# Triangular inverses by block doubling: one inverse in a packed column order in place of an inverse and its transpose

### What is the reference?

```python
def step(S, inp):
    qt, kt, vt, gt, bt = inp
    S = S * jnp.exp(gt)[..., None, None]
    kv = jnp.einsum('bhk,bhkv->bhv', kt, S)
    delta = (vt - kv) * bt[..., None]
    S = S + jnp.einsum('bhk,bhv->bhkv', kt, delta)
    o = jnp.einsum('bhk,bhkv->bhv', qt, S)
    return (S, o)
...
_, o = jax.lax.scan(step, S0, xs)
```

### What was edited?

Only one inverse, `X`, is kept. Its columns lie in an order in which the first (z = 0) and the second (z = 1) blocks of each pair of all four heads of a half fill two matrices of 128 columns each; every three levels the columns are put in a new order (`next_columns`). A's columns are copied to the same two orders (`low_order` by ScalarE, `high_order` by GpSimd). In each of the six levels both halves' products with A come first (two matmuls of 128 columns a half), then the transposes of the z = 1 columns of both halves (two a half), then the products of the two. ScalarE copies all transposes, VectorE masks and subtracts. The 32- and 64-row tiles go, and so do the copies of X by VectorE and the memsets of `steps`. The second half of the z projection moves ahead of both halves' first transposes, which now have A as input. The value transposes move to levels 5 and 6, their scaling from ScalarE to VectorE. The end is W times X, then the values. The masks (832 columns) come in a DMA of their own in place of 320 columns of the early tables. Some semaphores are merged.

```diff
-V_LEVELS = (4, 5)
+V_LEVELS = (5, 6)
...
+        def level_columns(t, b, lv, z):
+            t = t[:, 512 * b:512 * b + 512]
+            if lv % 3 == 1:
+                return t.rearrange("p (f z i) -> p f z i", f=2, z=2)[:, :, z, :]
+            if lv % 3 == 2:
+                return t.rearrange("p (z i f) -> p z f i", f=2, z=2)[:, z, :, :]
+            return t.rearrange("p (i f z) -> p z f i", f=2, z=2)[:, z, :, :]
...
+            sp.dma_start(level_sb, levels).then_inc(s["tables_in"], 16)
... GpSimd
-            for i in range(2):
-                nc.gpsimd.memset(steps[i], 0.0).then_inc(s["steps_zeroed"], 1)
...
+                if b == 1:
+                    pool.wait_ge(s["n2_done"], 2)
+                    for i in range(2):
+                        pool.wait_ge(s["aw_done"], 4 * i + 4)
+                        nc.gpsimd.tensor_copy(high_order(AL[1], i), AW[:, 4 * i:4 * i + 4, 0, :].rearrange("p h (z l) -> p h z l", z=2))\
+                            .then_inc(s["al_high"], 1)
... TensorE
+            project_z(1)
             pe.wait_ge(s["raw_v"], 2)
             for b in range(2):
-                pe.wait_ge(s["y_init"], b + 1)
-                transposes([(bank[3 + b][:, k * P:(k + 1) * P], Y[:, 4 * b + k, :]) for k in range(4)], s["x_T"])
-                if b == 0:
-                    project_z(1)
+                pe.wait_ge(s["aw_done"], 4 * b + 4)
+                transposes([(bank[3 + b][:, k * P:(k + 1) * P], AW[:, 4 * b + k, 0, :]) for k in range(4)], s["an_T"])
...
             for lv in range(1, LEVELS):
+                state, pairs = level_state(lv)
                 for b in range(2):
...
+                    pe.wait_ge(s["x_done"], 2 * (lv - 1) + b + 1)
+                    for f in range(2):
+                        last = nc.tensor.matmul(bank[0 if b == 0 else 7][:, f * P:(f + 1) * P],
+                                                level_columns(pairs, b, lv, 1)[:, f, :], level_columns(state, b, lv, 0)[:, f, :], start=True, stop=True)
                     last.then_inc(s["t_mm"], 1)
+                for b in range(2):
+                    transposes([(bank[3 + b][:, f * P:(f + 1) * P], level_columns(state, b, lv, 1)[:, f, :]) for f in range(2)], s["xt_T"])
                 for b in range(2):
                     pe.wait_ge(s["t_done"], 2 * (lv - 1) + b + 1)
+                    pe.wait_ge(s["xt_done"], 2 * (lv - 1) + b + 1)
+                    for g in (2 * b, 2 * b + 1):
+                        last = nc.tensor.matmul(bank[1 + b][:, g % 2 * P:(g % 2 + 1) * P], XT2[:, g, :], Tm[:, g, :], start=True, stop=True)
+                    last.then_inc(s["xx_mm"], 1)
+                if lv in V_LEVELS:
+                    value_transposes(V_LEVELS.index(lv))
... ScalarE
+            for b in range(2):
+                act.wait_ge(s["aw_done"], 4 * b + 4)
+                nc.scalar.activation(low_order(AL[0], b), AW[:, 4 * b:4 * b + 4, 0, :].rearrange("p h (m l) -> p h m l", l=8), ACT.Copy)\
+                    .then_inc(s["al_low"], 1)
+            silu_v(0)
+            copy_xt(1)
+            silu_z(0)
+            copy_xt(2)
+            silu_z(1)
+            copy_xt(3)
+            keep_columns(3)
+            copy_xt(4)
+            silu_v(1)
...
+            nc.scalar.activation(s_("kn"), s_("n2", HK, 2 * HK), ACT.Sqrt, bias=s_("eps", 2, 3)).then_inc(s["kn_done"], 1)
+            copy_xt(5)
+            copy_xt(6)
+            keep_columns(6)
... VectorE, one level
+                for b in range(2):
+                    dve.wait_ge(s["t_mm"], 2 * (lv - 1) + b + 1)
+                    V.tensor_tensor(Tm[:, 2 * b:2 * b + 2, :], bank[0 if b == 0 else 7][:, 0:2 * P].rearrange("p (g c) -> p g c", c=P), mask,
+                                    ALU.mult).then_inc(s["t_done"], 1)
+                for b in range(2):
+                    dve.wait_ge(s["xx_mm"], 2 * (lv - 1) + b + 1)
...
+                    V.tensor_tensor(new, old, step, ALU.subtract).then_inc(s["x_done"], 1)
+                if lv in V_LEVELS:
+                    values(V_LEVELS.index(lv))
```

More of the change, by code:

```diff
@@ L25 @@
 CHANNELS = (1, 0, 2, 3)
-BLOCK_LEVEL = 5
-V_LEVELS = (4, 5)
+V_LEVELS = (5, 6)
 HIDDEN_BANKS = ((3, 4), (5, 6), (0, 7))
@@ L51 @@
     ("wq", DC * D), ("wkT", DC * D), ("wv", DC * D),
-    ("tri", P), ("strict", P), ("m0", P // 2),
-    ("masks", 64 * (BLOCK_LEVEL - 1)), ("iota", E), ("ones", 1),
+    ("tri", P), ("strict", P), ("iota", E), ("ones", 1),
     ("conv_w", 4 * NCH), ("gate_norm", 1),
     ("rb1", FC), ("b1", E * FC), ("dt_bias", HV), ("rb2", E)])
+LEVELS_N = P // 2 + P * (LEVELS - 1)
 EARLY_CUTS = (0, EARLY["wq"][0], EARLY["wv"][0], EARLY_N)
@@ L68, with perceiver @@
 assert RING * DC * GK <= W_SLOTS * EXPERT_N
-def perceiver(nc, early, late, experts, ctx, ctx_T, bv, b2, out):
+def perceiver(nc, early, levels, late, experts, ctx, ctx_T, bv, b2, out):
     with ExitStack() as stack:
@@ L118, in perceiver @@
         strict = early_at("strict")
-        m0 = early_at("m0")
-        masks = early_at("masks").rearrange("p (l c) -> p l c", c=64)
+        level_sb = R2[:, 4352:4352 + LEVELS_N]
+        first_mask = level_sb[:, 0:P // 2]
+        pair_masks = level_sb[:, P // 2:LEVELS_N].rearrange("p (l c) -> p l c", c=P)
         ones = early_at("ones")
@@ L148, in perceiver @@
         gstrict = R1[:, 3072:4096].rearrange("p (h t) -> p h t", h=HV)
-        X = R1[:, 4096:5120].rearrange("p (h t) -> p h t", h=HV)
-        Y = R1[:, 5120:6144].rearrange("p (h t) -> p h t", h=HV)
+        XT2 = R1[:, 5120:5632].rearrange("p (g t) -> p g t", t=P)
+        Tm = R1[:, 5632:6144].rearrange("p (g t) -> p g t", t=P)
+        XL = [R1[:, 4096:5120], R2[:, 6144:7168], R1[:, 4096:5120]]
+        AL = [R1[:, 2048:3072], R2[:, 2048:3072]]
+        X = XL[2].rearrange("p (h t) -> p h t", h=HV)
         Bv = R1[:, 6144:7168].rearrange("p (h t) -> p h t", h=HV)
@@ L154, in perceiver @@
         zs = R2[:, 3072:4096].rearrange("p (h t) -> p h t", h=HV)
-        steps = [R2[:, 4096 + 1024 * i:5120 + 1024 * i].rearrange("p (h t) -> p h t", h=HV) for i in range(2)]
-        delta = R2[:, 6144:7168].rearrange("p (h t) -> p h t", h=HV)
+        Z = R2[:, 6144:7168].rearrange("p (h t) -> p h t", h=HV)
         core = R2[:, 7168:8192].rearrange("p (h t) -> p h t", h=HV)
@@ L210, in perceiver @@
         ctxT_in = [sem(f"ctxT_in{r}") for r in range(RING)]
-        x_done = [sem(f"x_done{r}") for r in range(2)]
         w1_in = [sem(f"w1_in{r}") for r in range(SLOTS)]
@@ L216, in half, with next_columns, low_order, high_order @@
             return t[:, c * P:(c + 1) * P]
-        def block_pairs(bs):
-            return [(slice(r, r + bs), slice(r + bs, r + 2 * bs)) for r in range(0, P, 2 * bs)]
+        def level_columns(t, b, lv, z):
[5 more added lines that the diff above has]
+            return t.rearrange("p (i f z) -> p z f i", f=2, z=2)[:, z, :, :]
+        def next_columns(t, b, z):
+            return t[:, 512 * b:512 * b + 512].rearrange("p (c f z i) -> p z f i c", c=2, f=2, z=2)[:, z, :, :, :]
+        def low_order(t, b):
+            return t[:, 512 * b:512 * b + 512].rearrange("p (l h m) -> p h m l", l=8, h=4)
+        def high_order(t, b):
+            return t[:, 512 * b:512 * b + 512].rearrange("p (l h z) -> p h z l", l=64, h=4)
+        def level_state(lv):
+            return XL[(lv - 1) // 3], AL[(lv - 1) // 3]
+        def split(t):
+            return t.rearrange("p f (i c) -> p f i c", c=2)
         def slot_full(e):
@@ L338, in _ @@
             pool.wait_ge(s["early_in"], 16)
[L339 to L342 removed]
+            for b in range(2):
+                nc.gpsimd.tensor_copy(low_order(XL[0], b), ident.rearrange("p (a m l) -> p a m l", a=1, l=8).to_broadcast([P, 4, 16, 8]))\
+                    .then_inc(s["x_ident"], 1)
             pool.wait_ge(s["tables_in"], 16)
@@ L365, in _ @@
                         pool.wait_ge(s["conv_v"] if d == 3 else s["pool_chain"], b + 1 if d == 3 else 6 * b + 2 * d + 1)
-            for lv in range(3, LEVELS):
-                pool.wait_ge(s["ty_mm"], 2 * (lv - 2))
-                nc.gpsimd.memset(steps[lv % 2], 0.0).then_inc(s["steps_zeroed"], 1)
             for e in range(E):
@@ L562, in _, with value_transposes @@
             pe.wait_ge(s["n2_read"], 1)
+            def value_transposes(b):
+                pe.wait_ge(s["zs_done"], 2)
+                pe.wait_ge(s["silu_done"], 3 + b)
+                transposes([(bank[5 + b][:, k * P:(k + 1) * P], qkvT[:, 2 * HK + 4 * b + k, :]) for k in range(4)], s["vT_done"])
             for lv in range(1, LEVELS):
-                bs = 2 ** lv
+                state, pairs = level_state(lv)
                 for b in range(2):
                     if lv == 1:
[L568 to L579, removed]
@@ new lines, in _ @@
+                        pe.wait_ge(s["al_low"], b + 1)
+                    if lv == 4:
+                        pe.wait_ge(s["al_high"], b + 1)
+                        pe.wait_ge(s["xc_done"], b + 1)
```

(148 more changed lines are left out.)

30 lines of the change are left out of this document (14 added, 16 removed).

### What did one profiled run look like?

One profiled execution on the slowest core, in us unless ns is written; L12 is line 12 of the kernel. 1 busy time (PEld: TensorE's weight loads), 2 busy tenths in 40 slices (PEclk: granted clock), 3 DMA queues, 4 the chain that ended last, 5 costly groups with the idle time before them and its releaser, 6 DMA issues.

```text
span 248.7 us, 4375 instructions
## 1 busy us (share of the span) xinstructions
PE 233.7 (94%) x1657; PEld 196.8 (79%) x1657; DVE 139.7 (56%) x320; ACT 131.1 (53%) x245; POOL 107.8 (43%) x67
## 2 busy tenths in 40 slices
PE   8989999999999988799959998999999999999994
PEld 7647777777777766699738997986579999999994
DVE  3155555555555546247793446354432749877784
ACT  5255555555555584268602052564433747966660
POOL 1066666666666664405799411000000334644451
PEclk9999999999999999999979999999999999999999
DMA  6999999999999935997000000000000276990000
GB/s 223 389 425 416 416 422 412 420 420 417 422 419 373 420 131 182 423 420 326 1 4 0 1 3 0 3 0 4 0 0 0 65 269 217 402 376 30 0 3 21
DMA packets 8388, 52.67 MB, mean 212 GB/s; under 512 B 937, under 2 KB 1202, under 8 KB 6322
## 3 DMA queue, kind: packets, MB, share of 16 engines
q1 hardware_dynamic: 8370, 52.43, 52.9%
HBM read 52.29 MB, written 0.13 MB: 211 GB/s over the span
## 4 chain that ended last, share of the span: by engine, by line
PE 80%; DVE 8%; DMA 6%; ACT 2%; issue 1%; SPq 1%; ACTq 0%; DVEq 0%
PE psum L393 36%; PE psum L461 13%; PE psum L388 8%; PE psum L703 8%; DMA late_sb<-in_ctx_T 6%; PE psum L575 3%; PE psum L589 3%; PE psum L384 2%; PE psum L627 1%; PE psum L654 1%; PE psum L523 1%; PE psum L611 1%; DVE w_lo L1256 1%; PE psum L683 1%; DVE ring L1106 1%
## 5 line engine op out<-in xcount | busy, mean ns | idle before, releaser
L326 POOL TENSOR_TENSOR ctx_lo<-ring,ctx_hi 128x1792 fp32r<-128x1792 f32 x13 | 52.5, 4035 | 39.8 <-ACT ctx_hi L767 39.8
L376 POOL TENSOR_TENSOR h_lo<-ring,h_hi 128x512 fp32r<-128x512 f32 x16 | 24.7, 1544 | 67.6 <-ACT h_hi L930 61.5
L393 PE MATMUL psum<-late_sb,work 128*128 128x448 f32 x112 | 44.7, 542 | 1.2 <-DMA late_sb<-in_ctx_T 1.2
L393 PEld LDWEIGHTS psum<-late_sb,work 128*128 128x128 f32 x112 | 20.2, 190 | 18.0 <-issue 17.5
L774 ACT ACTIVATE probsT_hi<-psum 128x512 fp32r<-128x512 f32 (+1 forms) x28 | 13.7, 542 | 31.8 <-PE psum L388 31.8
L990 DVE TENSOR_REDUCE smalls<-psum 128x1 f32<-128x896 f32 x14 | 15.3, 1091 | 23.1 <-PE psum L393 23.1
L393 PE MATMUL psum<-xT,late_sb 128*128 128x128 f32 x224 | 26.2, 276 | 0.1
L393 PEld LDWEIGHTS psum<-xT,late_sb 128*128 128x128 f32 x224 | 25.5, 192 | 0.3 <-DVE xT L1226 0.3
L767 ACT ACTIVATE ctx_hi<-ring 128x1792 fp32r<-128x1792 f32 x13 | 22.1, 1698 | 2.7 <-DMA ring<-in_ctx 2.7
L461 PE MATMUL psum<-ctx_hi,probsT_hi 128*128 128x256 f32 x98 | 20.6, 326 | 2.5 <-DVE probsT_lo L1014 2.5
L461 PEld LDWEIGHTS psum<-ctx_hi,probsT_hi 128*128 128x128 f32 x98 | 14.5, 191 | 7.3 <-issue 7.3
(11 more groups left out here) (230 smaller groups left out, 432.7 us busy)
## 6 DMA issues: line engine op xcount, KB each, us to landing
late_sb<-in_ctx_T SPq DMA_DIRECT2D x14, 896.0 KB, 13.1
ring<-in_ctx SPq DMA_DIRECT2D x14, 896.0 KB, 11.8
late_sb<-in_late SPq DMA_DIRECT2D x10, 825.0 KB, 11.6
late_sb<-in_experts SPq DMA_DIRECT2D x8, 1024.0 KB, 6.3
late_slots<-in_experts SPq DMA_DIRECT2D x8, 1024.0 KB, 7.9
early_sb<-in_early SPq DMA_DIRECT2D x1, 625.0 KB, 18.5
early_sb<-in_early SPq DMA_DIRECT2D x1, 512.0 KB, 3.6
early_sb<-in_early SPq DMA_DIRECT2D x1, 200.0 KB, 2.5
```

The source lines that it names most:

```text
L326: nc.gpsimd.tensor_tensor(ctxNv[1][:, r % 2], ring[:, r], ctxNv[0][:, r % 2], ALU.subtract).then_inc(s["ctx_lo"], 1)
L376: nc.gpsimd.tensor_tensor(hT[1][:, e % 2, at, :], h32[:, at, :], hT[0][:, e % 2, at, :], ALU.subtract).then_inc(s["h_lo_done"], 1)
L393: last = nc.tensor.matmul(o, lhs(c), rhs(c), start=(c == 0), stop=(c == n - 1))
```

### How fast was the old version?

| | before |
|---|---|
| median of 3 runs | 250.93 us (250.61 to 251.03) |
| profiled execution: time, span | 250.47 us, 248.7 us |
| TensorE (PE) busy | 233.7 us, 94% of the span |
| VectorE (DVE) / ScalarE (ACT) / GpSimd (POOL) busy | 139.7 / 131.1 / 107.8 us |
| chain that ended last, TensorE's share | 80% |
| DMA | 52.67 MB, mean 212 GB/s; about 420 GB/s in slices 2 to 13 of 40 |

### What was expected?

The prediction took TensorE to bound the level stage before, and the round through the engines after; -6.1 us (levels), -3.5 (earlier start) and +0.3 (mask transfer) made -9.3, so 241.6 us, range 239.2 to 245.2.

### Faster or slower?

The edit saved 2.9% of the run time.

| | before | after |
|---|---|---|
| median | 250.98 us (250.61 to 251.48, 4 runs) | 243.88 us (242.8 to 244.59, 4 runs) |
| ratio after/before | | 0.9712, 95% interval 0.9667 to 0.9758 |
| profiled execution: time, span | 250.47, 248.7 us | 244.44, 242.6 us |
| TensorE busy / instructions | 233.7 us / 1657 | 229.0 us / 1513 |

A forecast was written before the change was run, and what follows sets the result against it.

The forecast's parts named there:

- the sum: Whole kernel: -6.1 us for the level stage, -3.5 for its earlier start, +0.3 for the mask transfer, giving -9.3.
- the strided reads: Weight and data reads in the levels: could eat part of the gain; no size given.
- the start: Ahead of the level stage: it starts about 3.5 us sooner, with the z projection off the path and shorter VectorE setup.
- the z projection: Ahead of the level stage: 2.77 us, slowed by a granted clock of 0.62, leaves the path.
- the shorter setup on VectorE: Ahead of the level stage: helps it start about 3.5 us sooner; no size of its own.
- side waits: Over six levels: ScalarE's convolution wait and square-root table, value transposes and scaling, column copies add an estimated 1.5 us.
- the sum for it: One level's round: matmuls, transpose pair, ScalarE's copy, VectorE's step and four handovers, 3.0 to 3.1 us.
- The stage's sum: Level stage: six levels 18.5 us plus 1.5 make 20.0 instead of 26.1, saving 6.1.
- the rival: Levels: short TensorE gaps halve the clock, level about 5.7 us, stage 35, kernel near 256; slower by over 0.2%: 0.04.
- The mask transfer: The longer transfer of the masks may cost 0.3 us.

### Why the prediction came near, and where it failed

The forecast was 241.6 us with a range of 239.2 to 245.2; measured were 243.88 us, 7.1 less than before where 9.3 less was expected. Most of what is missing is one term that the sum did not have, the strided reads of two levels.

**Main cause.** The gain has two parts, the start of the levels and the levels themselves. The start was set by VectorE, whose setup of the 2x2 blocks comes ahead of the first transposes of each half (the heads go in two halves of four): the kernel before without that setup (it leaves the 2x2 blocks out), and otherwise the same, began its levels at 127.54 instead of 131.40 us and took 246.62 instead of 250.96 us; its clock did not fall either (mean 1.0 against 0.98 to 0.993). In the changed kernel the two setup steps take 1.0 us a half instead of 2.0 to 2.3, they come behind the transposes, and the first half's product no longer waits for the second half's setup; the levels begin at 128.00 us. Second, a level has 8 products on TensorE instead of 16, and 4 transposes of X or Y instead of 8. TensorE was busy 19.49 of 19.70 us in the first four. Each product runs as two passes, and 16 passes took 2.00 us with 64 columns and 2.05 with 128, so narrow products cost as much as full ones. With half of the products left out (two of four heads) in four levels of the kernel before, a level took 3.9 instead of 4.92 us and the kernel 246.88 instead of 250.93 us. By the chains of waits the changed kernel gains further because the transposes of X and their copy leave the end of each round: levels 2 and 4 take 3.4 and 3.2 us.

The two runs alone are worth 4.3 and 4.05 us. They are no parts of one sum, as the second leaves the last two levels as they were. Stage by stage the profiles say: 3.2 us from the start, 2.6 from the levels, and the levels would have given 2.1 more without the strided reads and 1.3 more in executions whose clock did not fall.

**The start: near in size, wrong in its main reason.** The forecast took 3.5 us off the start. Counted from the start of the products that A and W are made from, the trace shows 3.2 (10.2 against 7.03 us). The one price it gave was that of the z projection, 2.77 us between the two halves' transposes; the shorter setup on VectorE it named beside that, without a number. In the kernel before, moving the projection could gain nothing, as the transposes behind it waited for VectorE, whose last setup step ended at 130.79 us:

```profile
129.64 1.15 DVE L1116 TENSOR_TENSOR ring<-ring,work 128x256 f32<-128x256 f32 x1
130.97 0.60 PE L388 MATMUL psum<-early_sb,ring 128*128 128x128 f32 x4
```

With the projection moved ahead alone the kernel took 266.8 us, 15.9 more, and those transposes still waited 2.96 us for VectorE. The chain of waits had credited TensorE with time in which VectorE was working as long. Once VectorE's setup is short the projection does matter: with the setup left out and the projection in its old place, the second transposes came straight behind it. What the move earns in the changed kernel no run shows. An estimate from its rows: A of the first half was ready at 124.5 us, so its transposes (0.4), the projection (2.0) and the second half's transposes would have ended at about 127.5, before VectorE took up the second half at 127.76; the move would then be worth next to nothing.

**The levels: the read at a stride of 16 bytes was left out of the sum.** The forecast gave a level 3.0 to 3.1 us plus 1.5 us of side waits over all six, 20.0 us in all, and mentioned strided reads only as something that could eat part of the gain. Levels 2, 4 and 5 came to 3.2 to 3.4 us. Levels 3 and 6, which take one column in four (16 bytes apart), came to 4.5 and 4.3: their product with A took 2.25 us in level 3, but 1.16 us once both its operands were read contiguously (the wrong columns, the same amount of work). With that in both levels the kernel took 241.5 us and the six levels 20.2, against 22.3 with the strided reads in an execution whose clock did not fall (the changed kernel with four more products in its idle time): 2.1 us for the term that the sum put at nothing. Stride 2 (8 bytes, levels 2 and 5) cost nothing to be seen: 1.22 us in level 5 against 1.20 in level 4, where the columns are contiguous. The Trainium skill, page "SBUF — State Buffer", section "Door 1: The DMA port swizzle", states that lines of SBUF are 16 bytes long and that at least two hits a line are needed for full bandwidth. The trace agrees: fp32 columns 8 bytes apart are read at full speed, 16 bytes apart at about half.

That the 20.2 us come so near the forecast's 20.0 is partly luck. The 1.5 us of side waits are not in the trace where the forecast put them: ScalarE's table load and square root before level 5 were over at 144.9 us, before the transposes that it copies next, at 145.3. In their place every round is a little longer than the sum for it (3.2 us in levels 2 and 4 at full clock), and level 1 takes 3.6, as its second half starts 1.0 us behind the first.

**The last level.** The stage's sum hid that level 6 before took only 2.44 us: it needed no transposes after it, and its 64-row tiles no mask. The new form of 3.3 us, 4.3 with the stride, loses 1.9 us there.

**The clock: the rival was right in kind, not in its cause.** The strongest way to slower was half the clock because of the short gaps in every level, 256 us. These gaps did not lower it: from 132.64 us to the end of the stage the changed kernel was granted 1.00, with TensorE busy 3.08 of 3.49 us in level 2. The clock fell once, in level 1, for about 3.4 us (129.3 to 132.6), in the profiled execution; TensorE had been idle for 1.1 us and then 0.3 us shortly before. That cost 1.1 us of that level (4.71 against 3.64) and 1.3 of the six. Four more products in the 1.1 us of idle time left the median where it was (243.82 us), so what lets the clock fall stays open. In the kernel with only the projection moved it happened in full: 0.50 from 130 to 166 us and 8.6 us a level.

**The mask transfer** was given 0.3 us and cost nothing to be seen: the products over the context idled 0.3 us for their transfer, before 1.2, and what comes ahead of the levels started no later.

### What carries over to other kernels?

Before work is taken off a chain, look at what the next step on it waits for besides: work that fills another engine's wait is free, and moving it away can lengthen the idle time ahead of what follows; here the clock fell in that idle time and stayed low, and the kernel took 15.9 us more. Where an engine is saturated by many small products, count passes and not columns; once they are halved, the round through the other engines is the limit. In a packed layout see that no operand is read with one fp32 element in each 16 bytes. Putting the columns in a new order one level sooner would avoid it; what that costs was not tried.

### What did the runs show that was not expected?

In the kernel with only the projection moved, a TensorE that the records show busy for the whole of 32.5 us (132.5 to 165 us) stayed at 1.2 GHz throughout, doing fp32 products of 64 columns and transposes. The Trainium skill, page "TensorE: Matmul & The Clock Gate", section "What's actually happening", says that being throttled is the default and that activity releases it; here activity by the busy records did not for 32.5 us, and the measurement decides. The kernel before ran the same levels with a granted clock of 1.00, with the projection's passes of 512 columns just ahead of them. In the changed kernel the clock that fell in level 1 was back after about 3.4 us.

The weight read and the moving read at a stride of 16 bytes hide each other: mending one gives 0.1 to 0.2 of the 1.1 us.
